# Attention in a one-core-per-batch ViT tower: values and gates as pairs of 16-bit halves, query factors on GpSimd

**Profiler page.** One profiled execution on the slowest core, in us unless ns is written; L12 is line 12 of the kernel. 1 busy time (PEld: TensorE's weight loads), 2 busy tenths in 40 slices (PEclk: granted clock), 3 DMA queues, 4 the chain that ended last, 5 costly groups with the idle time before them and its releaser, 6 DMA issues.

```text
span 312.4 us, 6169 instructions; the slowest of 8 cores (310.3 to 312.4 us)
## 1 busy us (share of the span) xinstructions
PE 298.4 (96%) x2169; PEld 173.2 (55%) x2169; DVE 242.7 (78%) x436; ACT 188.4 (60%) x583; POOL 79.7 (26%) x79
## 2 busy tenths in 40 slices
PE   1998899999999999999999999999999999999995
PEld 0358764754754855755756656655454444455542
DVE  4987886899899899899899899747464999656331
ACT  6978554679879989889889889866422000021100
POOL 4799900183222231240200000073030000002130
PEclk9999999999999999999999999999999999999999
DMA  3760799998606606606506400699928980000003
GB/s 81 186 249 4 201 306 355 283 348 260 187 26 201 204 2 202 203 2 208 196 9 224 173 3 1 216 308 355 322 73 296 302 286 2 0 0 2 0 12 124
DMA packets 10367, 50.09 MB, mean 160 GB/s; under 512 B 1536, under 2 KB 2176, under 8 KB 8288
## 3 DMA queue, kind: packets, MB, share of 16 engines
q1 hardware_dynamic: 10080, 49.29, 49.1%
q10 hardware_dynamic: 256, 0.40, 0.5%
HBM read 48.64 MB, written 1.05 MB: 159 GB/s over the span
## 4 chain that ended last, share of the span: by engine, by line
PE 87%; DVE 6%; DMA 2%; ACT 2%; issue 1%; ACTq 0%; DVEq 0%
PE bank L1169 18%; PE bank L817 13%; PE bank L818 12%; PE bank L819 12%; PE bank L276 3%; PE bank L302 3%; PE bank L930 3%; PE bank L913 3%; PE bank L1206 2%; PE bank L1205 2%; PE bank L1204 2%; PE bank L869 2%; PE bank L867 2%; DMA base_parts<-in_outer 2%; PE bank L911 2%
## 5 line engine op out<-in xcount | busy, mean ns | idle before, releaser
L817 PE MATMUL bank<-group,x_high 128*128 128x256 bf16 (+1 forms) x256 | 83.9, 328 | 0.6 <-DVE x_low L580 0.6
L818 PE MATMUL bank<-group,x_high 128*128 128x256 f16 (+1 forms) x256 | 83.7, 327 | 0.0
L819 PE MATMUL bank<-group,x_low 128*128 128x256 bf16 (+1 forms) x256 | 83.7, 327 | 0.0
L677 DVE TENSOR_TENSOR group<-group 128x1536 f16<-128x1536 f32 x24 | 42.6, 1775 | 0.0
L731 POOL TENSOR_TENSOR base_parts<-base_parts 128x512 f16<-128x512 f32 x16 | 22.6, 1436 | 59.4 <-DVE work L1091 59.4
L817 PEld LDWEIGHTS bank<-group,x_high 128*128 128x128 f16 x256 | 24.9, 97 | 21.2 <-issue 7.8
L683 ACT ACTIVATE group<-group 128x1536 bf16<-128x1536 bf16 x24 | 35.3, 1495 | 0.0
L819 PEld LDWEIGHTS bank<-group,x_low 128*128 128x128 f16 x256 | 24.9, 97 | 17.2
L1169 PE MATMUL bank<-group,oT 128*128 128x512 bf16 (+1 forms) x144 | 33.3, 387 | 0.0
L818 PEld LDWEIGHTS bank<-group,x_high 128*128 128x128 f16 x256 | 24.9, 97 | 13.7
L731 POOL TENSOR_TENSOR group<-group 128x512 f16<-128x512 f32 x12 | 12.1, 1043 | 67.7 <-DMA group<-in_wo 52.3
(11 more groups left out here) (198 smaller groups left out, 581.8 us busy)
## 6 DMA issues: line engine op xcount, KB each, us to landing
group<-in_wqkv SPq DMA_DIRECT2D x32, 768.0 KB, 6.5
group<-in_wo SPq DMA_DIRECT2D x9, 1024.0 KB, 12.8
base_parts<-in_wo SPq DMA_DIRECT2D x7, 1024.0 KB, 25.9
group<-in_base SPq DMA_DIRECT2D x8, 512.0 KB, 6.7
out_rows<-h_rows SPq DMA_DIRECT2D x4, 256.0 KB, 2.1
ag<-in_ag SPq DMA_DIRECT2D x1, 544.0 KB, 23.2
bias<-in_base_b SPq DMA_DIRECT2D x1, 512.0 KB, 21.7
lb<-in_lb SPq DMA_DIRECT2D x1, 512.0 KB, 24.1
```

The lines of the kernel that those rows point to most:

```text
L677: nc.vector.tensor_tensor(packed(g, i)[1], words, halves(words)[0], ALU.subtract).then_inc(w_ready, 1)
L817: mm(out, xh[:, c, tok], wv[0], start=(c == first), stop=False, skip_group_check=True)
L818: mm(out, xh[:, c, tok], wv[1], start=False, stop=False, skip_group_check=True)
L819: last = mm(out, xl[:, c, tok], wv[0], start=False, stop=(c == KC - 1), skip_group_check=True)
```

**Timings so far.**

| | before |
|---|---|
| median of 3 runs, us | 314.49 (314.38 to 315.08) |
| the profiled execution: its own time, us | 314.14 |
| its span, first to last instruction, us | 312.4 (cores: 310.3 to 312.4) |
| busy over the span: PE, DVE, ACT, POOL | 96%, 78%, 60%, 26% |
| L956 ACT query times its reciprocal sum, 128x128 | x64, 423 ns each (four in a row: 1.28 to 1.32 us) |
| L1055 DVE query times exp(G), 128x512, in 80 to 220 us | x12, 690 ns |
| L677 DVE weight subtraction, 128x1536, in 80 to 220 us | x21, 1750 ns |
| L683 ACT weight copy, 128x1536, in 80 to 220 us | x21, 1495 ns |
| longest operation of L731 POOL seen in 128 to 156 us | 2.63 us |

**Computes.**

```python
h = tok_kernel(A_abslog, A_phase, x, 1024)          # 256 tokens of 1024 on each core
h = h + attention(layernorm(h), Wq, Wk, Wv, Wo)
h = h + ffn(layernorm(h))                            # base product and top-2 of 8 LoRA experts

# attention: 32 query heads, 8 key/value heads of 128; n = 64 positions
q, k, v = x @ Wq, x @ Wk, x @ Wv ;  g = k            # k, v, g repeated for 4 heads
o_lin = gla_scan(softmax(q), softmax(k), v, log_sigmoid(g) / 16)   # S = S*exp(g_t) + k_t v_t ; o = q_t S
y = sliding_window_attn(rope(q), rope(k), v)         # causal softmax in the block of 64
o = bf16(0.5 * y + 0.5 * o_lin) @ Wo
```

**Modification.** Values: V is kept as a 16-bit high half (ScalarE's copy from PSUM) and a remainder (VectorE), and so is P transposed plus the linear part (PT): ScalarE copies the high half, GpSimd subtracts, in the last two steps VectorE. Three 16-bit matmuls for each row half replace one in 32 bits. Gates: the upper 16 bits of the 32-bit word and a remainder by GpSimd, against a 16-bit copy of the summing matrix: two matmuls replace one. GpSimd multiplies the queries' exponentials by exp(G), and then by the reciprocal sums; ScalarE and VectorE did this. ScalarE's exponentials of G move from the end of the even step behind the query exponentials of the odd step. Weight copies, weight subtractions and the operations on output weights stand at other places. The addition that ends the query rotation becomes an operation of its own in VectorE's list.

```diff
-WO_SECOND, WO_RATE = 12, 3
+WO_TURNS = {1 + x // 2: ((x,), (x + 1,)) for x in range(0, WO_EARLY * WO_PARTS, 2)}
+WO_TURNS.update({13: ((16, 17, 18), (19, 20, 21)), 14: ((22, 23), (24,)), 15: ((25, 26), (27,))})
+PT_BY_DVE = 2
...
+    def gpsimd(pool, beside):
+        g_ = nc.gpsimd
+        def q_decay(n, p):
+            g, t = n // TILES, n % TILES
+            pool.wait_ge(qexp_done, n + 1)
+            pool.wait_ge(eG_done, g + 1)
+            positive(pool, t_done, n - 1)
+            g_.tensor_tensor(QD[:, p], E[:, p], eG[:, g % 2, t, :].unsqueeze(1).broadcast_to([P, GRP, DH]), ALU.mult).then_inc(q_raw, 1)
+            pool.wait_ge(qrs_ready, n + 1)
+            pool.wait_ge(q_raw, n + 1)
+            g_.tensor_tensor(QD[:, p], QD[:, p], qrs[:, p, :].unsqueeze(2).broadcast_to([P, GRP, DH]), ALU.mult).then_inc(q_decayed, 1)
+        def g_low(g):
+            pool.wait_ge(gate_ready, g + 1)
+            g_.tensor_tensor(gate_halves[1], gate.rearrange("p t d -> p (t d)"), gate_halves[0], ALU.subtract).then_inc(gate_low, 1)
+        def p_low(n, p):
+            if n < STEPS - PT_BY_DVE:
+                pool.wait_ge(pt_high, n + 1)
+                positive(pool, o_done, n - 1)
+                g_.tensor_tensor(PTL[:, p], PT[:, p], PTH[:, p], ALU.subtract).then_inc(pt_low, 1)
+        run([("qd", 1), ("gl", None), ("pl", 2)], [("qd", 1), ("pl", 2)], {"qd": q_decay, "gl": g_low, "pl": p_low}, beside)
...
         def cumulate(g):
-            pe.wait_ge(gate_ready, g + 1)
+            pe.wait_ge(gate_low, g + 1)
...
-            mm(G.rearrange("p t d -> p (t d)"), cum[:], gate[:].rearrange("p t d -> p (t d)"), start=True, stop=True,
-               skip_group_check=True).then_inc(G_done, 1)
+            for i in range(2):
+                last = mm(G.rearrange("p t d -> p (t d)"), m.cumb[:], gate_halves[i], start=(i == 0), stop=(i == 1), skip_group_check=True)
+            last.then_inc(G_done, 1)
...
         def values(n, p):
-            pe.wait_ge(pt_copied, n + 1)
+            pe.wait_ge(pt_low, n + 1)
+            pe.wait_ge(v_low, n // TILES + 1)
...
-            for b in range(2):
-                last = mm(OP[b].rearrange("p h t -> p (h t)"), V[own(b), (n // TILES) % 2, n % TILES, :], PT[own(b), p, :],
-                          start=True, stop=True, skip_group_check=True)
+            for i, (x, y) in enumerate(((VH, PTH), (VL, PTH), (VH, PTL))):
+                for b in range(2):
+                    last = mm(OP[b].rearrange("p h t -> p (h t)"), x[own(b), (n // TILES) % 2, n % TILES, :], y[own(b), p, :],
+                              start=(i == 0), stop=(i == 2), skip_group_check=True)
...
-        def q_share(n, p):
-            act.wait_ge(qrs_ready, n + 1)
-            act.wait_ge(qexp_done, n + 1)
-            for h in range(GRP):
-                last = a(E[:, p, h, :], E[:, p, h, :], ACT.Copy, scale=qrs[:, p, h:h + 1])
-            last.then_inc(q_shared, 1)
...
-            a(KV[:, g % 2], KVP, ACT.Copy).then_inc(kv_copied, 1)
+            a(K[:, g % 2], KVP[:, :, 0:DH], ACT.Copy).then_inc(kv_copied, 1)
+            a(VH[:, g % 2], KVP[:, :, DH:KVW], ACT.Copy).then_inc(v_high, 1)
...
+        def p_high(n, p):
+            act.wait_ge(pt_copied, n + 1)
+            positive(act, o_done, n - 1)
+            a(PTH[:, p], PT[:, p], ACT.Copy).then_inc(pt_high, 1)
...
-        run([("qe", 1), ("se", 2), ("qn", 1), ("o", 3), ("kvc", None), ("kg", None), ("tc", 1), ("ke", None), ("d", None)],
-            [("qe", 1), ("se", 2), ("qn", 1), ("o", 3), ("tc", 1)],
+        run([("qe", 1), ("se", 2), ("o", 3), ("kvc", None), ("kg", None), ("tc", 1), ("ke", None), ("ph", 2)],
+            [("qe", 1), ("d", None), ("se", 2), ("o", 3), ("tc", 1), ("ph", 2)],
...
-        def q_decay(n, p):
-            g, t = n // TILES, n % TILES
-            dve.wait_ge(eG_done, g + 1)
-            dve.wait_ge(q_shared, n + 1)
-            positive(dve, t_done, n - 1)
-            v.tensor_tensor(QD[:, p], E[:, p], eG[:, g % 2, t, :].unsqueeze(1).broadcast_to([P, GRP, DH]), ALU.mult).then_inc(q_decayed, 1)
...
+        def v_lows(g):
+            dve.wait_ge(v_high, g + 1)
...
+            v.tensor_tensor(VL[:, g % 2], KVP[:, :, DH:KVW], VH[:, g % 2], ALU.subtract).then_inc(v_low, 1)
...
-        run([("qm", 1), ("ss", 2), ("qi", 1), ("qr", 1), ("qd", 1), ("sp", 2), ("kr", None), ("ktl", 1), ("qtl", 1), ("pta", 2)],
-            [("qm", 1), ("ss", 2), ("qi", 1), ("qr", 1), ("kd", None), ("qd", 1), ("sp", 2), ("ktl", 1), ("qtl", 1), ("pta", 2)],
+        run([("qm", 1), ("qi", 1), ("qr", 1), ("ss", 2), ("qs", 1), ("sp", 2), ("kr", None), ("ktl", 1), ("qtl", 1), ("pta", 2), ("vl", None), ("pl", 2)],
+            [("qm", 1), ("ss", 2), ("qi", 1), ("qr", 1), ("qs", 1), ("kd", None), ("sp", 2), ("ktl", 1), ("qtl", 1), ("pta", 2), ("pl", 2)],
...
-            for i, (step, name) in enumerate(((n, "sp"), (n, "pta"), (n + 1, "ss"), (n + 1, "sp"))):
-                lows[step, name] = [(g, i)]
+            lows.update({(n, "qm"): [(g, 0)], (n, "sp"): [(g, 1)], (n + 1, "sp"): [(g, 2), (g, 3)]})
...
-            highs.update({(n, "ke"): [(g, 0), (g, 1)], (n + 1, "o"): [(g, 2)], (n + 1, "tc"): [(g, 3)]})
+            highs.update({(n, "qe"): [(g, 0), (g, 1)], (n + 1, "se"): [(g, 2)], (n + 1, "o"): [(g, 3)]})
```

More of the change, by code:

```diff
@@ L72 @@
 WO_PARTS = 4
-POOL_PER_STEP = 2
-WO_SECOND, WO_RATE = 12, 3
+WO_TURNS = {1 + x // 2: ((x,), (x + 1,)) for x in range(0, WO_EARLY * WO_PARTS, 2)}
+WO_TURNS.update({13: ((16, 17, 18), (19, 20, 21)), 14: ((22, 23), (24,)), 15: ((25, 26), (27,))})
+AUX_TURNS = {9: "ag", 10: "ag", 11: "lb", 12: "lb"}
+PT_BY_DVE = 2
 BASE_AFTER = [WO_EARLY + c // 2 for c in range(KC)]
@@ L480, in norm_stage @@
         ("rows_done", "stats", "var_ready", "sd_ready", "rs_ready", "shift_ready", "x_t", "x_hi", "x_lo"))
-    negated = sem("n_negated")
     xn_dve, xn_act = sem("n_xn_dve"), sem("n_xn_act")
@@ L538, in shifted @@
     def shifted(act):
-        nc.scalar.activation(shift[:, 0:1], mv[:, 0, 0:1], ACT.Copy, scale=-1.0).then_inc(negated, 1)
-        act.wait_ge(negated, 1)
+        nc.scalar.activation(shift[:, 0:1], mv[:, 0, 0:1], ACT.Copy, scale=-1.0).then_inc(shift_ready, 1)
+        act.wait_ge(shift_ready, 1)
         act.wait_ge(rs_ready, 1)
@@ L545, in normalise_act @@
     def normalise_act(act):
-        act.wait_ge(shift_ready, 1)
+        act.wait_ge(shift_ready, 2)
         nc.scalar.activation(xn[:, 0, half(1)], R[0][1][:], ACT.Identity, bias=shift[:, 1:2], scale=rs[:, 0, :]).then_inc(xn_act, 1)
@@ L599, in weights_stage @@
     w_in, base_in = [sem(f"w_in{i}") for i in range(RING)], [sem(f"base_in{i}") for i in range(KC)]
-    ag_in, lb_in = sem("ag_in"), sem("lb_in")
+    aux_in = sem("aux_in")
     w_first, w_ready, w_high, aux_ready, base_ready = (sem(n) for n in ("w_first", "w_ready", "w_high", "aux_ready", "base_ready"))
@@ L628, in home @@
         if piece == "ag":
-            return m.AG_words[:], io["ag"], ag_in, 1
-        return m.LB_words[:], io["lb"], lb_in, 1
+            return m.AG_words[:], io["ag"], aux_in, 2
+        return m.LB_words[:], io["lb"], aux_in, 2
     def split(eng, g, i):
@@ L640, in aux_split @@
     def aux_split(eng):
-        eng.wait_ge(aux_ready, 2)
+        eng.wait_ge(aux_ready, 2 * AUX_PARTS)
     def base_split(eng):
@@ L652, in load, with low @@
         eng.dma_start(words, src).then_inc(landed, 16)
-    def low(eng, engine, piece, done, parts=1):
+    def low(eng, engine, piece, done, parts=1, chosen=None):
         words, _, landed, turn = home(piece)
@@ L657, in low @@
         n = words.shape[-1] // parts
-        for x in range(parts):
+        for x in chosen or range(parts):
             part = words[:, x * n:(x + 1) * n]
@@ L665, in low_pool, with low_aux @@
         low(pool, nc.gpsimd, ("w", 0, i), w_first, POOL_PARTS)
-    def low_aux(pool, piece):
-        low(pool, nc.gpsimd, piece, aux_ready, AUX_PARTS)
+    def low_aux(pool, piece, x):
+        low(pool, nc.gpsimd, piece, aux_ready, AUX_PARTS, [x])
     def low_later(dve, g, i):
@@ L724, in low @@
         n = N // parts
[L725 to L728, removed]
         part = words[:, i * n:(i + 1) * n]
@@ L733, in low, with low_pool @@
             last.then_inc(done, 1)
-    def low_pool(pool, x, i):
+    def low_pool(pool, x, i, turn):
+        pool.wait_ge(m.kt_copied, turn + 1)
         low(pool, nc.gpsimd, x, wo_first, WO_PARTS, i)
@@ L749, in attention_stage @@
     sem, bank = m.sem, m.bank
-    ident, rope, masks, cum, xh, xl = m.ident, m.rope, m.masks, m.cum, m.xh, m.xl
+    ident, rope, masks, xh, xl = m.ident, m.rope, m.masks, m.xh, m.xl
     W = Region(m.work, m.work_words)
-    KV = W.take(2, TILES, KVW)
-    K, V = KV[:, :, :, 0:DH], KV[:, :, :, DH:KVW]
+    K = W.take(2, TILES, DH)
+    VH, VL = (W.take(2, TILES, DH, dt=F16) for _ in range(2))
     kx, gate, Ek, eGn = (W.take(TILES, DH) for _ in range(4))
@@ L765, in attention_stage @@
     PT = W.take(2, H2 * P)
```

(85 more changed lines are left out.)

**Forecast.** TensorE was taken to set the pace: 3.2 us saved on the gate sum and 4.8 on the value products, together 8, less 3.5 to 4 for waits, about 4.3 us faster. Predicted 310.2 us, range 306.8 to 315.2.

**After the run.** About level: a run takes 0.35% more time than it did.

The changed kernel took 316.08 us (median; 315.92 at least) where the kernel before took 314.53 in the same measurement: ratio 1.0035, 95% interval 1.0019 to 1.0052, slower by a third of a per cent. Left out of these ratios, as slow runs, are one of five executions of the changed kernel in the first measurement (329.29 us) and two of twelve in the second (333.4 us), and three of seventeen of the kernel before there. The two profiled executions of the changed kernel show the same waits; what sets them apart is TensorE's granted clock.

What follows compares the result with a forecast made beforehand.

Steps and rivals of the forecast that it cites:

- What bounds the kernel is TensorE's stream: From 80 to 220 us TensorE is busy for all 140.00 us; only shortening its stream or making it wait counts.
- Gate sum, 0.4 us less, 8 times: On TensorE, two 16-bit matmuls replace the 0.62 us gate sum in 32 bits: 3.2 us saved in all.
- Values, 0.3 us less, 16 times: On TensorE, six 16-bit matmuls in three overlapped 0.11 us slots replace 0.64 us of value products: 4.8 us saved.
- VectorE arrives at about the same time, a wait of some 0.4 us in each of 8 groups: In odd steps, VectorE's sum of P comes no earlier, so the 0.7 us gained there turns largely into a wait.
- ScalarE's output copy may hold the transposes: ScalarE's output copy, now behind a weight copy, may delay TensorE's transposes; no size of its own given.
- GpSimd's factors just enough time: GpSimd's two query factors, 1.38 us for 512 columns, need 2.8 us between exponentials and transposes, just enough.
- The other side: GpSimd's factors stretched beside VectorE, even queries' transposes wait 1.5 us or more: 12 us lost, about 318 us; slower 0.22.

Runs made afterwards that it cites:

- the first measurement: The changed kernel timed against the kernel before: 316.08 us against 314.53, ratio 1.0035, with stretches of lowered TensorE clock.
- the second measurement: The changed kernel, unaltered, timed again among the follow-up experiments against the kernel before: 312.84 us against 313.29, ratio 0.9984.

**Why the prediction was wrong.**

The main cause of the measured outcome is a wait that took back the whole gain inside attention: TensorE's stream got shorter, but its score products then waited for VectorE's sum of P (the transposed probabilities plus the linear part), 5.3 us in six groups where 4.1 us had been saved. A second cause, a lowered clock, turned the small gain that was left into a small loss. The prediction was 310.2 us, 306.8 to 315.2, that is 4.3 us faster, with 0.69 on faster; the measurement gave 316.08, ratio 1.0035, 1.6 us slower. The same kernel at full clock took 312.84 us, ratio 0.9984 (0.9975 to 0.9993), inside the range but 0.5 us faster than before, not 4.3. Of the 5.8 us between the forecast and the measured change, 3.8 are there at full clock as well, and 2.0 came with the lower clock, as far as two measurements at different times can be compared.

- **"What bounds the kernel is TensorE's stream"**: true before, when it was busy for all of 140 us, and no longer true after, when 4.4 us of it were recorded as waits. The forecast counted TensorE's terms in full and the side engines' roughly.
- **Gate sum, 0.4 us less, 8 times**: measured 0.29 (0.62 to 0.33 us), 2.3 us in all instead of 3.2. **Values, 0.3 us less, 16 times**: measured 0.20 (0.64 to 0.44), 3.2 instead of 4.8. The row halves did overlap: six 16-bit matmuls on halves of the rows took 0.44 us, where six slots of 0.11 us one after the other would be 0.66, but not the 0.33 of three slots. Together 5.5 us instead of 8.
- **"VectorE arrives at about the same time, a wait of some 0.4 us in each of 8 groups"**: this is the step that failed within the kernel. A score step is one tile of rows for four query heads, a group two of them; between the second and the fourteenth step lie six groups. In the step shown by the profile the scores began 4.09 us after the transposes instead of 3.27, a wait of 0.82 us; in the six groups it was 0.54 to 1.18 us, 5.3 us in all, twice the forecast. The expected gain of these groups was 6 x (0.29 + 2 x 0.20) = 4.1 us, and their twelve steps took 136.6 us against 135.7 before: VectorE arrived later than before, not at the same time. The prediction had named the two weight subtractions in a row but not the second cause, operations of VectorE on two SBUF inputs that were stretched beside GpSimd's query factors; it had looked at the two engines side by side only for what GpSimd would lose. The sum of the rotated queries went from 693 to 966 ns, each key product from 349 to 703. The Trainium skill, "GPSIMD Engine Reference", section 1 Specifications, lists the SBUF interfaces as shared with VectorE, with contention for its instructions with two SBUF inputs. The trace agrees for these two, and for the rotation's second product, which has one input in PSUM and stayed at 681 ns beside GpSimd's first factor; the weight subtraction, which has two SBUF inputs as well, kept its 1.75 us, and GpSimd's operation beside it went from 0.64 to 2.24 us.
- **Both causes, tested**: with the second GpSimd multiplication cut to one element a head, which leaves the queries unscaled, the two key products were back at 0.61 us in the step shown and the kernel took 308.85 us (0.9824); with one subtraction put back into VectorE's wait for the exponentials it took 309.83 us (0.9853) with the same arithmetic as the change. Either takes most of the wait away: 133.0 and 133.3 us for the twelve steps, where the change took 136.6. Of the 5.3 us some 1.7 stay before the scores with the first edit; with the second none stay there, but the transposes come 1.9 us late in all, held by VectorE's key products. With the gate sum in 32 bits again the twelve steps took 136.9 us: here a gain ahead of a chain that sets the pace was worth 0.2 of 1.7 us.
- **"ScalarE's output copy may hold the transposes", "GpSimd's factors just enough time"**: no such wait is among those recorded in the change. GpSimd's pair took 1.13 and 1.27 us on average, 2.4 in all, less than the 2.8 us assumed. The forecast took 3.5 to 4 us off for waits, of which the groups' 0.4 us explain 3.2; the rest had no row of its own.
- **The other side**: the prediction put slower at 0.22, by way of GpSimd's stretched factors before the transposes and at 318 us. Slower came about in another way, the clock, which had no term in the sum. In the first measurement all eight cores had stretches at 0.81 of 2.4 GHz, between the two levels of 1.2 and 2.4, 15 to 30 us in all; at that clock 0.19 of the time is lost, 2.8 to 5.7 us by estimate. Core by core, the second measurement's spans were shorter by 1.7 us (core 2) to 4.1 us (core 5, two stretches of 15.1 us). Ahead of the first of them core 5's TensorE had been busy without a gap from 40 us on, as it had on core 2 of the kernel before and on core 5 in the second measurement, where the clock stayed at 1.00. The Trainium skill, "TensorE: Matmul & The Clock Gate", section "Seeing it yourself", describes a peak-current limit that takes a whole die to 13/16, 81.2%, once three of its cores run dense matmuls. The level agrees with the 0.81 here; the rest does not. With all eight cores busy the clock was 1.00 for the whole of attention in six of the eight profiled executions, and when it fell it did not always take the die: with the factors back on ScalarE and VectorE cores 6 and 7 were at 0.81 for 159 us while cores 4 and 5 of the same die stayed at 1.00. Its advice to budget that clock for all-core work does not fit either.
- **What stays open**: why the clock fell in the first measurement. It isn't the code alone, as the same code held 1.00 in the second. It isn't the chip alone, as on one chip the variant with the factors back on ScalarE and VectorE had the lower clock in all of its runs where three others kept 1.00. The changed kernel and its variants were never run in one measurement with the clock lowered, so nothing shown here says that the change calls for the lower clock more readily.

**What to carry to other kernels.**

When one engine is busy all the time and two others are busy for seven eighths of it, a cut of the first can be worth no more than the slack of the second's chain: measure how long before the first engine's need the second one's result is ready (here 0.1 us), and count nothing beyond it. Then ask whether the change makes that chain longer, as it did here. Work handed to GpSimd is not free for VectorE: look at which of VectorE's operations with two SBUF inputs will run beside it, and put there the ones that read PSUM, or leave a filler in the wait that the move opens (here worth 3.3 us). Read the granted clock of every core before a difference of 1% is put down to the code, and measure again where it is below 1.00.

**What the runs showed of the hardware.**

- A 128x512 sum of two SBUF tensors on VectorE took 0.69 us alone, 0.97 on average beside GpSimd's 128x512 products in the change, and 1.26 on average, up to 1.68, with the weight subtraction put back ahead of it. In the other direction GpSimd's 128x512 products took 1.04 to 1.55 us.
- VectorE's 128x1536 weight subtraction, from SBUF as well, kept 1.75 us beside GpSimd; GpSimd's 128x256 subtraction took 2.24 us beside it and 0.64 elsewhere. A product with one input in PSUM kept its 0.68 us.
- TensorE's clock was granted at 0.81 in stretches of 4.5 to 15 us in the change and of some 159 us in one variant. In these two executions cores went in pairs, not by die: in the change's profiled execution cores 4 and 5 shared their stretches and cores 6 and 7 of the same die had only the first of the two; in the variant cores 4 and 5 had none and cores 6 and 7 159 us.
- Two 32-bit matmuls on the two row halves took 0.64 us together; six 16-bit ones on the same halves took 0.44.
